# A loop over 16 pairs of heads in place of 32 heads, in an attention and feed-forward kernel

**Trace summary.** How to read it: one execution, slowest core, us unless ns; L and a number is a source line. 1 busy time by engine, 2 the same in 40 slices (tenths; PEclk the granted TensorE clock), 3 DMA queues, 4 the chain that set the end, 5 groups by cost and what they waited for, 6 DMA issues and landing times.

```text
span 149.1 us, 2615 instructions; the slowest of 8 cores (147.7 to 149.1 us)
## 1 busy us (share of the span) xinstructions
PE 135.2 (91%) x833; PEld 114.0 (76%) x833; DVE 121.4 (81%) x268; ACT 100.1 (67%) x230; POOL 89.8 (60%) x94
## 2 busy tenths in 40 slices
PE   0499988999988998999999999999999979999993
PEld 0298877888776676888788877888878858879993
DVE  0489757958999999999997998999999887777612
ACT  3425586977976598696867759786899587751300
POOL 1000079556856687666658756667798899993300
PEclk9999999999999999999999999999999999999999
DMA  4999997498999981474779207935993910000002
GB/s 107 205 288 322 332 339 243 149 228 274 275 313 323 320 296 41 97 253 43 232 202 338 112 8 144 347 134 169 257 348 101 353 49 0 0 2 0 0 4 70
DMA packets 10526, 27.28 MB, mean 183 GB/s; under 512 B 1552, under 2 KB 2320, under 8 KB 9360
## 3 DMA queue, kind: packets, MB, share of 16 engines
q1 hardware_dynamic: 10080, 26.32, 57.8%
q10 hardware_dynamic: 432, 0.79, 2.3%
HBM read 26.84 MB, written 0.26 MB: 182 GB/s over the span
## 4 chain that ended last, share of the span: by engine, by line
PE 38%; DVE 31%; ACT 11%; issue 8%; DMA 7%; SPq 4%; ACTq 0%; DVEq 0%
DMA wm_a<-in_w_mod_a 7%; DVE neg_max L904 6%; PE ps L551 5%; DVE mod_sum L717 4%; DVE pt_lo L883 3%; PE ps L537 3%; PE ps L581 3%; SPq L325 3%; PE ps L687 2%; PE ps L583 2%; PE ps L582 2%; ACT pt_hi L1121 2%; ACT probs L1141 2%; PE ps L521 2%; PE ps L565 2%
## 5 line engine op out<-in xcount | busy, mean ns | idle before, releaser
L1251 POOL TENSOR_TENSOR wo_lo<-wo_in,wo_hi 128x512 fp32r<-128x512 f32 x28 | 37.2, 1332 | 7.6 <-ACT wo_hi L1096 7.6
L1265 POOL TENSOR_TENSOR probs<-probs,row_rec 128x512 f32<-128x512 f32 x25 | 26.5, 1059 | 19.2 <-DVE row_rec L874 18.9
L1141 ACT ACTIVATE probs<-ps,neg_max 128x512 f32<-128x512 f32 x32 | 22.1, 690 | 12.5 <-DVE neg_max L904 12.5
L883 DVE TENSOR_TENSOR pt_lo<-ps,pt_hi 128x512 fp32r<-128x512 f32 x32 | 21.9, 684 | 2.5 <-ACT pt_hi L1121 2.2
L904 DVE TENSOR_REDUCE neg_max<-ps 128x1 f32<-128x512 f32 x32 | 21.6, 676 | 2.5 <-PE ps L527 2.5
L1121 ACT ACTIVATE pt_hi<-ps 128x512 fp32r<-128x512 f32 x32 | 19.2, 599 | 5.9 <-PE ps L537 5.6
L537 PEld LDWEIGHTS ps<-ident,probs 128*128 128x128 f32 x128 | 15.9, 140 | 4.3
L537 PE MATMUL ps<-ident,probs 128*128 128x128 f32 x128 | 19.1, 272 | 0.0
L1096 ACT ACTIVATE wo_hi<-wo_in 128x512 fp32r<-128x512 f32 x28 | 17.8, 634 | 0.2 <-DMA wo_in<-in_wo_pack 0.2
L581 PE MATMUL ps<-wo_hi,v_lo 128*128 128x512 f32 x28 | 12.3, 438 | 2.3 <-issue 1.3
L521 PE MATMUL ps<-kt_hi,q_hi 128*128 128x512 f32 x32 | 14.2, 445 | 0.1
(11 more groups left out here) (170 smaller groups left out, 323.5 us busy)
## 6 DMA issues: line engine op xcount, KB each, us to landing
wo_in<-in_wo_pack SPq DMA_DIRECT2D x7, 1024.0 KB, 8.1
wq_in<-in_wq_pack SPq DMA_DIRECT2D x8, 512.0 KB, 10.8
wm<-in_w_mod SPq DMA_DIRECT2D x16, 256.0 KB, 6.7
wm_a<-in_w_mod_a SPq DMA_DIRECT2D x8, 256.0 KB, 10.1
rope_in<-in_rope_pack SPq DMA_DIRECT2D x8, 256.0 KB, 9.9
wv_in<-in_wv_pack SPq DMA_DIRECT2D x8, 256.0 KB, 4.2
wo_last<-in_wo_pack SPq DMA_DIRECT2D x1, 1024.0 KB, 8.0
w_ffn_sb<-in_w_ffn SPq DMA_DIRECT2D x1, 1024.0 KB, 10.9
```

The costliest lines, as they stand in the source:

```text
L883: v.tensor_tensor(pt_lo[:, g % 2, :, h, :], t_bank[i % 2][:, :].rearrange("p (j q) -> p j q", q=P), pt_hi[:, g % 2, :, h, :].bitcast(fp32) ...
L1141: a.activation(probs[:, i % PROBS, :], s_bank[i % 2][:, :], ACT.Exp, bias=neg_max[:, i % PROBS:i % PROBS + 1], accum_out=row_sum[:, i % PR ...
L1251: gp.tensor_tensor(wo_lo[:, m % WO_RING, :], wo_in[:, m // GH % 2, m % GH, :], wo_hi[:, m % WO_RING, :].bitcast(fp32), ALU.subtract).then_ ...
L1265: gp.tensor_tensor(probs[:, n % PROBS, :], probs[:, n % PROBS, :], row_rec[:, n % PROBS:n % PROBS + 1].broadcast_to((P, S)), ALU.mult).the ...
```

**Old kernel.**

| what | value |
|---|---|
| time, median of 3 runs | 151.16 us (151.04 to 151.37) |
| span of the profiled execution, slowest core | 149.1 us (cores 147.7 to 149.1) |
| TensorE matmul busy | 135.2 us (91%) |
| VectorE busy | 121.4 us (81%), 268 instructions |
| ScalarE busy | 100.1 us (67%) |
| GpSimd busy | 89.8 us (60%) |
| chain that ended last | PE 38%, DVE 31%, ACT 11%, issue 8%, DMA 7% |
| granted TensorE clock | full in every slice of the span |

**Reference program.**

```python
mod = (_silu(L0_c) @ L0_wmod).reshape(2, 6, 1, -1)
sa, ca, ga, sb, cb, gb = (mod[:, n] for n in range(6))
ga = (2 * (ga >= 0) - 1) * jnp.maximum(jnp.abs(ga), 0.25)      # gb likewise
h = _layernorm(x) * (1 + ca) + sa
# attention on h:
q = (rmsnorm(h @ w_qa, g_qa) @ w_qb).reshape(b, s, NH, QK).transpose(0, 2, 1, 3)     # rope on 64 of 192 columns
k_c, k_rope = rmsnorm(kv[..., :KVR], g_kva), kv[..., KVR:]                            # kv = h @ w_kva
k_nope, v = split(k_c @ w_kvb)
attn = jax.nn.softmax(jnp.einsum('bhqd,bhkd->bhqk', query, key_s) * scaling, axis=-1)
out = jnp.einsum('bhqk,bhkd->bhqd', attn, v).reshape(b, s, NH * VD) @ w_o
x = x + ga * out
h = _layernorm(x) * (1 + cb) + sb
x = x + gb * (h @ W.T + bias + lora(h))
```

**Change tried.** The loops of TensorE, VectorE, ScalarE and GpSimd run over 16 pairs of heads. Both heads' scores are made in a row; from the fifth pair on one reduction gives both maxima (before that there are two); one reciprocal serves a pair; one ScalarE copy and one VectorE subtraction split both heads' turned probabilities; the turns stand two pairs behind (for pairs 0 and 1 one pair). The two score banks and the two turn banks become one tensor each. Only the last head is normalised by VectorE (before: seven heads). The sign and size of the gates go through the bank of the weighed latents, and the casts of rope weights 2 and 3 go from ScalarE to GpSimd. The modulation sums, the gates and the last group's output weights get new places in the loop, as do two loads. The matmuls stay the same. In the diff below, lines taken out are shown only up to the loops; the old loops stand above.

```diff
-T_LAG = 3
-WO_LAG = 7
-O_LAG = 10
+PAIRS = NH // 2
+O_LAG = 5
+WO_LAG = 4
+T_LAG = 2
+SINGLE_MAX = 4
...
-ABSORBED_IN = {3: 4, 5: 5, 11: 6, 15: 7}
-GATED_AT, HIGH_AT, LOW_AT = (20, 21, 22, 24), (24, 25, 26, 27), (25, 28, 29, 31)
-GATE_A_AT, GATE_B_AT = 7, 19
-GATE_STEPS = (8, 10, 14), (20, 22, 27)
+ABSORBED_IN = {1: 4, 2: 5, 5: 6, 7: 7}
+GATED_AT, HIGH_AT, LOW_AT = (9, 10, 11, 12), (10, 11, 12, 13), (10, 11, 12, 13)
+GATE_A_AT, GATE_B_AT = 6, 12
+ON_VECTOR = (NH - 1,)
+GATE_STEPS = (6, 7, 8), (12, 13, 13)
 SUM_AT = {GATE_A: 0, SHIFT_B: 1, GATE_B: 2, SCALE_B: 0}
-SUMMED_IN = {GATE_A: (3, 4, 5, 6), SHIFT_B: (10, 11, 11, 12), GATE_B: (15, 15, 18, 18), SCALE_B: (23, 26, 30, NH)}
+SUMMED_IN = {GATE_A: (2, 3, 4, 5), SHIFT_B: (6, 6, 7, 7), GATE_B: (8, 9, 9, 10), SCALE_B: (11, 12, 13, 14)}
...
+        s_pair, t_pair = (ctx.enter_context(nc.psum_tensor(f"ps_{n}", [P, 2, S], fp32)) for n in "st")
+        ps = [pair[:, k, :] for pair in (s_pair, t_pair) for k in range(2)]
+        ps += [ctx.enter_context(nc.psum_tensor(f"ps{i}", [P, S], fp32))[:, :] for i in range(4, 8)]
...
-            return i >= WO_LAG and i % GH == GH - 1
+            return i in ON_VECTOR
...
             load_wq(1, True)
             for g in range(2, 5):
                 load_wq(g)
+            load_wq(5)
             load_mod(GATE_A, 0)
-            load_wq(5)
             load_wo(0)
             load_wo(1)
             for g in range(6, G):
                 load_wq(g)
             for g in range(2, G):
-                if g <= 4:
-                    load_mod((SHIFT_B, GATE_B, SCALE_B)[g - 2], g - 1)
+                if g <= 3:
+                    load_mod((SHIFT_B, GATE_B)[g - 2], g - 1)
                 load_wo(g)
+                if g == 4:
+                    load_mod(SCALE_B, 3)
...
+            def turn_probs(p):
+                for i in (2 * p, 2 * p + 1):
+                    pe.wait_ge(*normed_by(i))
+                    if i == 1:
+                        pe.wait_ge(w_lo_ready, 2 * 1)
+                    wait_count(pe, t_lo_ready, p)
+                    for j in range(KT):
+                        last = turn(t_bank[i % 2][:, j * P:(j + 1) * P], probs[:, i % PROBS, j * P:(j + 1) * P], ident[:, :])
+                    last.then_inc(t_done, 1)
...
+            for p in pairs():
+                g, odd = divmod(p, 2)
+                scores(2 * p)
+                scores(2 * p + 1)
+                if not odd and p > 0 and group_in(g + 1):
+                    query(g + 1)
+                if p == 4:
+                    weigh_latents(0, pt_lo)
+                if p > 2 and p != 3:
+                    turn_probs(p - T_LAG)
+                if p == 0:
                     turn_query(0, 1)
...
+                    absorb(2)
+                    query(1)
+                    absorb(3)
+                if not odd and group_in(g - 2) is not None:
                     values(g - 2)
...
+                if odd and group_in(g + 1):
                     turn_query(g + 1)
...
+                if p in ABSORBED_IN:
+                    if odd:
+                        wait_count(pe, v_lo_ready, g - 1)
+                    wait_count(pe, w_lo_ready, 2 * (ABSORBED_IN[p] - 1 - (ABSORBED_IN[p] <= EARLY_ABSORB + 1)))
+                    absorb(ABSORBED_IN[p])
+                if p in (1, 2):
+                    turn_probs(p - 1)
+                if p >= O_LAG:
+                    project(2 * (p - O_LAG))
+                    project(2 * (p - O_LAG) + 1)
+                if p in (GATE_A_AT, GATE_B_AT):
+                    kind = (GATE_A_AT, GATE_B_AT).index(p)
+                    pe.wait_ge(x_ready, g - 1)
+                    pe.wait_ge(mod_summed, (1, 3)[kind])
+                    mod_rows(pv_bank, SUM_AT[(GATE_A, GATE_B)[kind]]).then_inc(mod_used, 1)
+                if p - 1 in (GATE_A_AT, GATE_B_AT):
+                    pe.wait_ge(extra_copied, (GATE_A_AT, GATE_B_AT).index(p - 1) + 1)
+                if odd and group_in(g - 1) is not None:
+                    weigh_latents(g - 1, pt_hi)
+                    if p > 3:
+                        weigh_latents(g - 1, pt_lo)
+            first_left = NH - 2 * O_LAG
+            turn_probs(PAIRS - 2)
             project(first_left)
...
             project(first_left + 1)
...
             values(G - 2)
+            turn_probs(PAIRS - 1)
+            project(first_left + 2)
             weigh_latents(G - 1, pt_hi)
             weigh_latents(G - 1, pt_lo)
...
+            project(first_left + 3)
...
+            def invert(p):
+                pair = slice(2 * p % PROBS, 2 * p % PROBS + 2)
+                dve.wait_ge(exp_done, 2 * (p + 1))
+                v.reciprocal(row_rec[:, pair], row_sum[:, pair]).then_inc(rec_ready, 1)
+            def normalise(p):
+                for i in (2 * p, 2 * p + 1):
+                    if on_vector(i):
+                        dve.wait_ge(rec_ready, p + 1)
+                        v.tensor_scalar(probs[:, i % PROBS, :], probs[:, i % PROBS, :], row_rec[:, i % PROBS:i % PROBS + 1], None,
+                                        ALU.mult).then_inc(normed_dve, 1)
+            def find_max(p):
+                if p < SINGLE_MAX:
+                    for i in (2 * p, 2 * p + 1):
+                        dve.wait_ge(s_done, i + 1)
+                        v.reduce_max(neg_max[:, i % PROBS:i % PROBS + 1], s_bank[i % 2][:, :], AX_X,
+                                     negate=True).then_inc(max_ready, 1)
+                    return
+                pair = slice(2 * p % PROBS, 2 * p % PROBS + 2)
+                dve.wait_ge(s_done, 2 * (p + 1))
+                v.reduce_max(neg_max[:, pair], s_pair[:, :, :], AX_X, negate=True).then_inc(max_ready, 2)
+            def probs_low(p):
+                g, half = divmod(p, 2)
+                heads = slice(2 * half, 2 * half + 2)
+                dve.wait_ge(t_hi_ready, p + 1)
+                v.tensor_tensor(pt_lo[:, g % 2, :, heads, :].rearrange("p j h q -> p h j q"),
+                                t_pair[:, :, :].rearrange("p h (j q) -> p h j q", q=P),
+                                pt_hi[:, g % 2, :, heads, :].rearrange("p j h q -> p h j q").bitcast(fp32),
+                                ALU.subtract).then_inc(t_lo_ready, 1)
...
+            for p in pairs():
+                g, odd = divmod(p, 2)
+                if p == 0:
+                    absorbed_low(1)
+                if p >= 2:
+                    invert(p - 1)
+                    normalise(p - 1)
+                if p == 2:
+                    absorbed_low(4)
+                find_max(p)
+                if p == 0:
+                    query_low(0, 1)
+                    absorbed_low(2)
+                    rope_query(1)
+                    invert(0)
+                if p == 1:
+                    absorbed_low(3)
+                if p == 2:
+                    probs_low(0)
+                if not odd and p > 0 and group_in(g + 1):
+                    rope_query(g + 1)
+                if p == 4:
+                    sum_sections(p)
+                if p > 3:
+                    probs_low(p - T_LAG)
+                if odd and group_in(g + 1):
                     query_low(g + 1)
...
+                if p == 3:
+                    probs_low(1)
+                if p != 4:
+                    sum_sections(p)
+                if p in ABSORBED_IN and p > 1:
+                    absorbed_low(ABSORBED_IN[p])
+                if not odd and group_in(g - 2) is not None:
                     values_low(g - 2)
...
+                finish_gates(p, (0, 1, 2))
+                for h in range(GH):
+                    if GATED_AT[h] == p:
+                        gate_wo_last(h)
+            invert(PAIRS - 1)
+            normalise(PAIRS - 1)
+            probs_low(PAIRS - 2)
             values_low(G - 2)
...
+            probs_low(PAIRS - 1)
...
+            def probs_high(p):
+                g, half = divmod(p, 2)
+                act.wait_ge(t_done, 2 * (p + 1))
+                if half == 0:
                     wait_count(act, pv_done, g - 1)
...
+                heads = slice(2 * half, 2 * half + 2)
+                a.activation(pt_hi[:, g % 2, :, heads, :].rearrange("p j h q -> p h j q"),
+                             t_pair[:, :, :].rearrange("p h (j q) -> p h j q", q=P), ACT.Copy).then_inc(t_hi_ready, 1)
+            def exponentials(p):
+                wait_count(act, t_done, 2 * (p - PROBS // 2 + 1))
+                for i in (2 * p, 2 * p + 1):
+                    act.wait_ge(max_ready, i + 1)
+                    a.activation(probs[:, i % PROBS, :], s_bank[i % 2][:, :], ACT.Exp,
+                                 bias=neg_max[:, i % PROBS:i % PROBS + 1],
+                                 accum_out=row_sum[:, i % PROBS:i % PROBS + 1]).then_inc(exp_done, 1)
+            for p in pairs():
+                g, odd = divmod(p, 2)
+                if not odd and p > 4 and group_in(g - 2) is not None:
                     copy_weighed(g - 2)
...
```

(168 more changed lines are left out.)

44 lines of the change are left out of this document (removed).

**Outcome.** New time over old: 1.0194, so slower.

The changed kernel takes 153.85 us (153.25 to 155.33, four runs), the kernel before 151.1 us beside it: ratio 1.0194, 95% interval 1.0157 to 1.023. It is slower, outside the range of the prediction, and on the other side.

The account below looks back on a forecast made before the run. VectorE was taken to lead before 60 us, TensorE to be full from 80 to 100. About 2 us won early plus 0.7 later, less 0.5 in the last pair, made about 2 us faster: 149.1 us, range 146.8 to 152.0.

Parts of the forecast that it names:

- TensorE is full from 80 us on and has room before 60: Loop windows: TensorE needs 20.7 us for 80 to 100 us, with room of some 2.3 us before 60.
- the 2 us forecast for the early stretch: Up to 60 us, VectorE's 2.4 us less work was to shorten the path by about 2 us.
- Six normalisations go to GpSimd, which has room, at 14 of 20 us: Loop: six of seven 684 ns normalisations leave VectorE, saving it 4.1 us; GpSimd pays 1041 ns for each.
- VectorE loses about 11 us: VectorE in the loop: reciprocals 2.5 us, normalisations 4.1 and pairing 5 go, mostly where TensorE is full.
- the pairing: VectorE: twelve paired maxima and sixteen paired subtractions save 5 us, about 0.18 us of each operation being fixed.
- The last pair costs 0.5 us in coarser steps: Loop's end: a split and a subtraction of about 1.1 us each between last turns and last weighing lose 0.5 us.
- The strongest way to the other side: Paired loop: TensorE stalls 0.4 us in each of twelve pairs, about 153 us; chance of any slower result 0.28.

**Why the prediction was wrong.**

The main cause: in the paired loop GpSimd is late from about 96 us on, and VectorE and TensorE wait behind it. With 26 of GpSimd's 32 subtractions for the output weights (1.4 us each) cut to one column and the late load moved ahead, the changed kernel falls from 123.9 to 119.8 us, counted on each core from its first scores to its end. The load alone moved leaves it at 123.9, so the 4.1 us are those of the subtractions on GpSimd. The same subtractions cost the old loop 1.5 us (121.8 to 120.3). So they cost the new loop 2.6 us more than the old one, the loss counted in this way is 2.1 us, and without them the paired loop is 0.5 us the faster. (The median times of the slowest core differ by 2.75 us; they also hold what sets the cores apart.)

The steps of the prediction, which said 149.1 us, 2 us faster:

- *TensorE is full from 80 us on and has room before 60.* Right: 40 to 60 us held 105 matmuls before and 119 after. The steps from one matmul's start to the next that were longer than usual (over the lower quartile for matmuls of the same tiles and shapes) add up, 12 to 36 us after the first scores, to 5.1 us of excess before and 2.9 after: the 2 us forecast for the early stretch were won. From 36 us on they add up to 6.0 before and 10.3 after, and to 6.2 with the subtractions cut and the load moved ahead: the loss is there.
- *Six normalisations go to GpSimd, which has room, at 14 of 20 us.* This step failed. The 14 us are of 80 to 100 us; between 120 and 130 us, where the last pairs' products are made, GpSimd was busy for 10.0 of 10 us before the change already. Price and count were right (1054 ns each, 31 in all), the place was not. From 67 to 102 us after the first scores GpSimd now has 11 products instead of 8, and its 16 subtractions take 24.2 us instead of 21.5, since they and VectorE's operations hold each other up (last section). So it ran from 95.7 to 130.4 us without a gap and started the product of head 30 3.5 us after its reciprocal. With only the four subtractions for the last group's weights cut to one column, the ratio fell from 1.019 to 1.003. Yet the six normalisations alone are not the cause: moved to GpSimd in the old loop they left the time where it was (ratio 0.9989), and moved back to VectorE in the new loop they made it slower still (125.1 to 125.9 us from the first scores instead of 123.9). What else of the new order matters, and how much, was not tried piece by piece.
- *VectorE loses about 11 us.* It lost 6.6 us of busy time, and the most mis-sized term is the pairing, at 1.8 us instead of 5. The forecast took 0.18 us for each of 28 joined operations from the difference in duration of a wide and a narrow one. But an operation starts before the one ahead of it has ended. A single maximum, 0.68 us long, holds up the next instruction for 0.59 us, a paired one, 1.20 us long, for 1.12: the pair saves 0.06 us. A reciprocal, 154 ns long, holds up the next instruction for 0.07 us, and the sixteen that went gave 1.7 us instead of 2.5. The 684 ns of a normalisation were the mean of four at 0.49 us and one at 1.47, which ran beside a subtraction of GpSimd; the six gave 3.2 us instead of 4.1.
- *The last pair costs 0.5 us in coarser steps.* About right: from the start of head 31's turns to the start of the last matmul of the low weighing it is 3.0 us before and 3.9 after, 0.9 us.
- *The strongest way to the other side: TensorE stalls 0.4 us in each of twelve pairs for maxima and exponentials, 153 us.* The time was near (149.1 us and twelve such stalls would be 153.9), the mechanism was not what decided. TensorE does stall more, for exponentials (2.1 us in three places) and between the weighings of the high and the low part, but with that second wait moved away the end stayed (ratio 1.018), and with GpSimd's subtractions cut and the load moved ahead the paired loop is no slower than the old one with the same cut (119.8 against 120.3 us).

A second, smaller loss was not foreseen at all. The load of the last group's weights stands in SyncE's queue behind a wait for GpSimd's eighth low part, which ends 50.5 us after the first scores instead of 46.3. It takes 10.8 us from issue to landing instead of 8.0, and the new order uses it at 90.7 us instead of 92.9. VectorE waited 0.2 to 1.1 us for it on five cores (before, it landed 7.6 us ahead of its use); three of them took 124.1, 124.7 and 125.4 us from the first scores, where the others took 123.9, and the slowest core sets the time. With the load moved ahead all counted cores took 123.8 to 124.0. The ratio went from 1.0194 to 1.0142, but the intervals overlap, so by the times this gain is not shown.

Not settled: how much of the 4.1 us is GpSimd's own queue and how much the longer operations of VectorE while GpSimd works, since cutting GpSimd's operations took both away. Both show: on a core that did not wait for the load, TensorE's weight loads waited 3.3 us for VectorE's low part of the probabilities and 1.4 us for GpSimd's low part of the output weights; with the subtractions cut and the load moved ahead, 1.4 us and nothing. Of the 4.1 us, 3.3 are already won at the last scores (91.6 to 88.3 us after the first), the rest after.

**What to carry to other kernels.**

An engine's room is read where the moved work must be done by, not from a window in the middle: an engine that is full in the last tenth of a loop has no room for work that the tail waits for, however idle it is on average. When joined operations are to save a fixed cost, take the distance between starts of neighbours, not the difference of durations. And a load that waits on a count of a slow engine is part of that engine's queue: look how far ahead of its use it lands before the use is moved forward.

**What the runs showed of the hardware.**

Operations of VectorE and of GpSimd that read SBUF held each other up, and the one that started second took longer. In the changed kernel (start, us):

```profile
51.99 1.27 POOL L1305 TENSOR_TENSOR wo_lo<-wo_in,wo_hi 128x512 fp32r<-128x512 f32 x1
52.10 1.71 DVE L726 SCALAR_TENSOR_TENSOR mod_sum<-wm,s_col,mod_sum 128x512 f32<-128x512 f32 x1
47.48 2.55 POOL L1319 TENSOR_TENSOR probs<-probs,row_rec 128x512 f32<-128x512 f32 x2
48.39 0.74 DVE L726 SCALAR_TENSOR_TENSOR mod_sum<-wm,s_col,mod_sum 128x512 f32<-128x512 f32 x1
```

The step of a sum on VectorE took 1.71 us when it started 0.1 us behind a subtraction of GpSimd. It took 0.74 us when the second of two products started behind it, and then the two products took 2.55 us together, where two otherwise take 2.04. Likewise the gating of a weight tile took 1366 ns in the mean from 95 to 130 us against 683 with GpSimd's subtractions cut to one column, the last step of a gate 1566 against 696, a comparison with a constant 1518 against 415. The paired maximum, which reads PSUM, did not change (1206 against 1215). In GPSIMD Engine Reference, section "Specifications", the Trainium skill has the SBUF interfaces of GpSimd shared with VectorE, with contention for VectorE's instructions in a 2-port mode or with two SBUF inputs. The trace agrees for the sum, the gating and the gate, which have two inputs in SBUF; the comparison has one, and no run here shows in which mode it ran. GpSimd's own subtractions were longer too, 1478 ns in the mean of 95 to 130 us against 1346 in the same stretch of the kernel before. So work given to a second engine came back in part as longer work on the first.
